# A transformer layer with sorted experts: the expert numbers' register load in four parts, a first group of three blocks, and a new order on every engine

### What is the reference?

```python
def attn(x):
    q = jnp.einsum('bsd,ed->bse', x, w_q) + b_q
    k = jnp.einsum('bsd,ed->bse', x, w_k) + b_k
    v = jnp.einsum('bsd,ed->bse', x, w_v) + b_v
    attn = jax.nn.softmax(jnp.einsum('bqd,bkd->bqk', q, k) * scaling, axis=-1)
    out = jnp.einsum('bqk,bkd->bqd', attn, v)
    return jnp.einsum('bsd,ed->bse', out, w_out) + b_out

def ffn(x):
    logits = x @ gate_w.T
    top_v, sel = jnp.max(logits, axis=-1), jnp.argmax(logits, axis=-1)
    rw = jax.nn.sigmoid(top_v)
    for e in range(8):
        xs = x * (rw * (sel == e))[:, None]
        out = out + (xs @ w_up[e].T) * jax.nn.silu(xs @ w_gate[e].T) @ w_down[e].T

x = x + attn(layernorm(x))
x = x + ffn(layernorm(x))
```

### Which lines change?

The four parts of the change are these. `GROUPS` becomes (3, 4, 4, 4) in place of (4, 4, 4, 3). The 15 expert numbers are written in four pieces and loaded into registers by four loads, later in TensorE's list. GpSimd weighs each batch's rows as soon as its count has been taken, and computes the inverse deviations of batches 4 and 5 ahead of the scatters. The lists of TensorE, VectorE and ScalarE are reordered throughout, and most steps get another PSUM bank: on TensorE the dense experts of batch 5 now come ahead of the sorted groups, and `count` comes behind the attention of batch 5. The diff, cut to its core, with the second half of TensorE's list in full:

```diff
--- before.py
+++ after.py
-GROUPS = (4, 4, 4, 3)
+GROUPS = (3, 4, 4, 4)
...
+            routing_constants()
             sort_constants()
-            routing_constants()
...
             count_earlier(0)
+            weigh_rows(0)
+            count_earlier(1)
+            weigh_rows(1)
+            count_earlier(2)
+            weigh_rows(2)
             inverse_std2(3)
-            count_earlier(1)
-            count_earlier(2)
-            weigh_rows(0)
-            weigh_rows(1)
+            inverse_std2(4)
+            inverse_std2(5)
             count_earlier(3)
-            weigh_rows(2)
             weigh_rows(3)
-            inverse_std2(4)
             scatter_rows(0)
             scatter_rows(1)
-            inverse_std2(5)
             scatter_rows(2)
...
-                nc.vector.tensor_scalar(gate_at[:, 0:BLOCKS], block_expert[:, :], float(EXPERTS - 1), float(HIDDEN),
-                                        ALU.min, ALU.mult).then_inc(blocks_ready, 1)
+                for g in range(len(GROUPS)):
+                    last = nc.vector.tensor_scalar(gate_at[:, 4 * g:4 * g + GROUPS[g]], block_expert[:, blocks_of(g)],
+                                                   float(EXPERTS - 1), float(HIDDEN), ALU.min, ALU.mult)
+                last.then_inc(blocks_ready, 1)
...
-            def load_experts():
-                pe.wait_ge(blocks_ready, 1)
-                pe.wait_ge(down_by_expert_in, 16)
-                found = [pe.alloc_register(f"gate_of_block{j}") for j in range(BLOCKS)]
-                pe.load(found, gate_at[0:1, 0:BLOCKS])
+            def load_experts(g):
+
+                if g == 0:
+                    pe.wait_ge(blocks_ready, 1)
+                    pe.wait_ge(down_by_expert_in, 16)
+                found = [pe.alloc_register(f"gate_of_block{FIRST_OF[g] + k}") for k in range(GROUPS[g])]
+                pe.load(found, gate_at[0:1, 4 * g:4 * g + GROUPS[g]])
...
-                                            slot_xs_t[:, j, :], gate_up[:, :, bass.ds(gate_of[j], HIDDEN)],
+                                            slot_xs_t[:, j, :], gate_up[:, :, bass.ds(gate_of[k], HIDDEN)],
...
-                                            down_by_expert[:, bass.ds(2 * gate_of[j], D)], start=True, stop=True)
+                                            down_by_expert[:, bass.ds(2 * gate_of[k], D)], start=True, stop=True)
...
+            pe.wait_ge(chosen_done, 2)
+            value(4, 5)
+            value(5, 6)
+            turn_probs(4, 4)
+            pe.wait_ge(chosen_done, 3)
+            turn_probs(5, 0)
+            warm_up(1, 7)
+            attend(4, 7)
+            pe.wait_ge(x_mid_done, 4)
+            attend(5, 3)
+            pe.wait_ge(xm_by_vector, 4)
+            turn_xm(3, 5)
             query(6, 6)
             query(7, 4)
-            pe.wait_ge(xm_by_vector, 4)
-            turn_xm(3, 3)
-            value(5, 2)
-            turn_probs(4, 1)
-            logits(3, 7)
-            scores(5, 0)
-            pe.wait_ge(chosen_done, 3)
-            attend(4, 5)
-            scores(6, 3)
+            logits(3, 0)
+            scores(6, 2)
+            scores(7, 1)
+            pe.wait_ge(x_mid_done, 5)
+            value(6, 7)
+            pe.wait_ge(x_mid_done, 6)
+            value(7, 3)
+            pe.wait_ge(xm_by_vector, 5)
+            turn_xm(4, 5)
             count(6)
-            scores(7, 4)
-            turn_probs(5, 1)
-            value(6, 2)
-            value(7, 7)
-            pe.wait_ge(x_mid_done, 5)
-            attend(5, 5)
-            pe.wait_ge(xm_by_vector, 5)
-            turn_xm(4, 0)
-            gate_of = load_experts()
-            logits(4, 1)
-            turn_probs(6, 2)
-            turn_probs(7, 6)
-            attend(6, 7)
-            attend(7, 0)
-            turn_xs(4, 3)
-            turn_unrouted(4, 5)
             pe.wait_ge(xm_by_vector, 6)
             turn_xm(5, 4)
-            warm_up(1, 2)
-            gate_and_up(4, 0, 2)
-            gate_and_up(4, 1, 1)
-            gate_and_up(4, 2, 6)
-            gate_and_up(4, 3, 7)
-            logits(5, 0)
-            warm_up(1, 5)
-            down_first(4, 5)
+            logits(4, 0)
+            logits(5, 7)
+            warm_up(1, 3)
+            turn_probs(6, 3)
+            warm_up(2, 5)
+            attend(6, 5)
+            turn_unrouted(4, 4)
+            turn_probs(7, 2)
+            turn_unrouted(5, 6)
+            warm_up(1, 3)
+            turn_xs(4, 3)
+            attend(7, 0)
+            gate_and_up(4, 0, 1)
+            turn_xs(5, 7)
+            gate_and_up(4, 1, 4)
+            gate_and_up(4, 2, 5)
+            gate_and_up(4, 3, 2)
+            gate_and_up(5, 0, 6)
+            gate_of0 = load_experts(0)
+            gate_of1 = load_experts(1)
+            gate_of2 = load_experts(2)
+            gate_and_up(5, 1, 3)
+            gate_of3 = load_experts(3)
+            gate_and_up(5, 2, 0)
+            gate_and_up(5, 3, 7)
             pe.wait_ge(xm_by_vector, 7)
-            turn_xm(6, 3)
-            warm_up(1, 4)
+            turn_xm(6, 1)
+            pe.wait_ge(xm_by_vector, 8)
+            turn_xm(7, 4)
+            turn_slots(0, 5)
+            down_first(4, 2)
+            down_first(5, 6)
+            slot_gate_and_up(0, 3, gate_of0)
+            turn_slots(1, 0)
+            turn_slots(2, 1)
             logits(6, 4)
-            pe.wait_ge(xm_by_vector, 8)
-            turn_xm(7, 2)
-            turn_unrouted(5, 1)
-            logits(7, 6)
-            turn_unrouted(6, 3)
-            turn_xs(5, 0)
-            down_rest(4, 5)
-            turn_slots(0, 2)
-            turn_unrouted(7, 4)
-            turn_xs(6, 7)
-            turn_xs(7, 6)
-            turn_slots(1, 1)
-            pe.wait_ge(y_done, 1)
-            slot_gate_and_up(0, 5, gate_of)
-            turn_slots(2, 3)
-            slot_gate_and_up(1, 2, gate_of)
-            turn_slots(3, 4)
-            slot_gate_and_up(2, 1, gate_of)
+            pe.wait_ge(hid_done, 8)
+            logits(7, 7)
+            slot_gate_and_up(1, 5, gate_of1)
             turn_slot_hidden(0, 0)
-            slot_gate_and_up(3, 3, gate_of)
-            turn_slot_hidden(1, 5)
-            slot_down(0, 7, gate_of)
-            turn_slot_hidden(2, 6)
-            slot_down(1, 4, gate_of)
-            turn_slot_hidden(3, 2)
-            gate_and_up(5, 0, 0)
-            gate_and_up(5, 1, 1)
-            slot_down(2, 5, gate_of)
-            slot_down(3, 3, gate_of)
+            slot_gate_and_up(2, 3, gate_of2)
+            turn_slots(3, 1)
+            slot_down(0, 4, gate_of0)
+            turn_slot_hidden(1, 7)
+            turn_xs(6, 0)
+            down_rest(4, 2)
+            slot_gate_and_up(3, 5, gate_of3)
+            slot_down(1, 1, gate_of1)
             pe.wait_ge(slot_y_done, 1)
-            gate_and_up(5, 2, 7)
-            gate_and_up(5, 3, 6)
-            pe.wait_ge(slot_y_done, 2)
-            gate_and_up(6, 0, 4)
-            gate_and_up(6, 1, 2)
-            pe.wait_ge(hid_done, 5)
-            gate_and_up(6, 2, 0)
+            turn_xs(7, 4)
+            turn_slot_hidden(2, 3)
+            down_rest(5, 6)
+            turn_slot_hidden(3, 7)
+            slot_down(2, 2, gate_of2)
+            turn_unrouted(6, 0)
+            turn_unrouted(7, 1)
+            slot_down(3, 5, gate_of3)
+            gate_and_up(6, 0, 3)
+            pe.wait_ge(xs_lo_ready, 4)
+            gate_and_up(6, 1, 4)
+            pe.wait_ge(y_done, 2)
+            gate_and_up(6, 2, 6)
+            gate_and_up(6, 3, 7)
+            gate_and_up(7, 0, 0)
             pe.wait_ge(slot_y_done, 3)
-            gate_and_up(6, 3, 5)
-            pe.wait_ge(hid_done, 6)
-            gate_and_up(7, 0, 1)
+            gate_and_up(7, 1, 2)
+            gate_and_up(7, 2, 1)
             pe.wait_ge(slot_y_done, 4)
-            gate_and_up(7, 1, 3)
-            pe.wait_ge(hid_done, 7)
-            gate_and_up(7, 2, 7)
-            pe.wait_ge(hid_done, 8)
-            gate_and_up(7, 3, 6)
-            down_last(7, 0, 4, 2)
-            down_first(5, 0)
-            down_last(7, 1, 4, 2)
-            down_rest(5, 0)
-            down_last(7, 2, 4, 2)
-            down_first(6, 5)
-            down_last(7, 3, 4, 2)
-            down_rest(6, 5)
+            gate_and_up(7, 3, 5)
+            down_last(7, 0, 3, 4)
+            down_first(6, 6)
+            down_last(7, 1, 3, 4)
+            down_rest(6, 6)
+            down_last(7, 2, 3, 4)
+            down_last(7, 3, 3, 4)
```

More of the change, by code:

```diff
@@ L533, in _ @@
             keep_xn(0, 4)
+            keep_xn(1, 5)
             round_weights()
[L535 to L539, removed]
-            keep_q(2, 4)
[L541 to L552, removed]
+            keep_xn(2, 6)
+            keep_q_bias(2)
+            keep_q(0, 7)
+            keep_q(1, 0)
+            keep_q(2, 4)
+            exponents(0, 5)
+            exponents(1, 1)
+            keep_vo(0, 2)
+            keep_vo(1, 7)
+            keep_probs(0, 0)
```

(276 more changed lines are left out.)

101 lines of the change are left out of this document (16 added, 85 removed).

### What did one profiled run look like?

One profiled execution on the slowest core, in us unless ns is written; L12 is line 12 of the kernel. 1 busy time (PEld: TensorE's weight loads), 2 busy tenths in 40 slices (PEclk: granted clock), 3 DMA queues, 4 the chain that ended last, 5 costly groups with the idle time before them and its releaser, 6 DMA issues.

```text
span 91.2 us, 1883 instructions
## 1 busy us (share of the span) xinstructions
PE 79.3 (87%) x598; PEld 73.4 (80%) x598; DVE 63.9 (70%) x258; ACT 47.1 (52%) x136; POOL 44.4 (49%) x75
## 2 busy tenths in 40 slices
PE   3997968999988999998389799799999999999910
PEld 3996756899777889987379799599999999999900
DVE  4072799878979994899744879862975779885310
ACT  0501258499889879636870443588874334450000
POOL 6743309900035455473787883000003777877780
PEclk9999999999999999999975999999999999999999
DMA  1879939960000000000231333996000100111221
GB/s 27 268 205 344 167 108 343 315 167 0 0 0 0 0 4 7 0 0 0 70 106 58 117 117 61 296 363 210 0 0 7 29 29 29 54 31 44 80 72 44
DMA packets 9609, 8.60 MB, mean 94 GB/s; under 512 B 877, under 2 KB 8945, under 8 KB 9600
## 3 DMA queue, kind: packets, MB, share of 16 engines
q1 hardware_dynamic: 8304, 6.57, 24.6%
q0 software_dynamic: 864, 1.58, 5.2%
q10 hardware_dynamic: 432, 0.33, 1.3%
HBM read 4.40 MB, written 4.53 MB: 98 GB/s over the span
## 4 chain that ended last, share of the span: by engine, by line
PE 51%; issue 12%; POOL 11%; DMA 10%; DVE 7%; ACT 2%; POOLq 2%; SPq 1%; DVEq 0%; ACTq 0%
POOL out_x L361 11%; DMA x_all<-in_x 10%; PE bank L1111 9%; PE bank L1094 8%; PE bank L1066 4%; PE bank L1075 4%; PE bank L1087 4%; PE bank L1212 4%; PE bank L1123 4%; PE bank L1102 3%; PE bank L1162 2%; PE bank L1205 2%; POOLq L50 2%; ACT xm_t L475 1%; DVE rows L732 1%
## 5 line engine op out<-in xcount | busy, mean ns | idle before, releaser
L361 POOL DMA_INDIRECT out_x<-slot_y,slot_rows x15 | 14.7, 977 | 18.5 <-DVE slot_y L886 14.2
L505 ACT ACTIVATE tanh_g<-bank 128x256 f32<-128x256 f32 x16 | 6.1, 384 | 9.3 <-PE bank L1153 9.3
L1111 PE MATMUL bank<-vo,probs_t 128*128 128x128 f32 x64 | 10.0, 315 | 0.6 <-ACT probs_t L461 0.3
L1151 PE MATMUL bank<-xs_hi,gate_up_lo 128*128 128x256 f32 x32 | 10.4, 325 | 0.0
L1111 PEld LDWEIGHTS bank<-vo,probs_t 128*128 128x128 f32 x64 | 9.3, 225 | 1.3 <-DVE rows L732 0.7
L1033 PE MATMUL bank<-ident 128*128 128x128 f32 x48 | 8.7, 338 | 1.6 <-POOL ident L273 1.6
L352 POOL DMA_INDIRECT sorted_rows<-rows,slot x8 | 8.1, 1016 | 3.5 <-issue 2.0
L1033 PEld LDWEIGHTS bank<-ident 128*128 128x128 f32 x48 | 7.9, 250 | 1.6 <-POOL ident L273 1.6
L1152 PE MATMUL bank<-xs_lo,gate_up_hi 128*128 128x256 f32 x32 | 9.0, 280 | 0.0
L1153 PE MATMUL bank<-xs_hi,gate_up_hi 128*128 128x256 f32 x32 | 8.9, 279 | 0.0
L453 ACT ACTIVATE probs<-bank,neg_max 128x256 f32<-128x256 f32 x16 | 7.4, 474 | 2.7 <-DVE neg_max L721 2.7
(11 more groups left out here) (150 smaller groups left out, 203.8 us busy)
## 6 DMA issues: line engine op xcount, KB each, us to landing
sorted_rows<-blank SPq DMA_DIRECT2D x1, 1927.5 KB, 8.5
slot_rows<-sorted_rows SPq DMA_DIRECT2D x3, 514.0 KB, 5.5
x_all<-in_x SPq DMA_DIRECT2D x2, 256.0 KB, 5.6
x_all<-in_x SPq DMA_DIRECT2D x1, 512.0 KB, 9.0
gate_up<-in_gate_up_t SPq DMA_DIRECT2D x1, 512.0 KB, 10.0
out_x<-y_all SPq DMA_DIRECT2D x4, 128.0 KB, 2.0
slot_rows<-sorted_rows SPq DMA_DIRECT2D x1, 385.5 KB, 6.4
attn_sb<-in_attn_w ACTq DMA_DIRECT2D x1, 257.5 KB, 3.8
```

What stands on the lines that cost most here:

```text
L361: nc.gpsimd.indirect_dma_start(out=out_rows, out_offset=bass.IndirectOffsetOnAxis(ap=slot_rows[:, j, TOKEN].bitcast(I32), axis=0), in_=slo ...
L1111: last = nc.tensor.matmul(banks[b][:, cols(t)], probs_t[:, i % DEEP, j, cols(t)], vo[:, i, j, :], start=(j == 0), stop=(j == BT - 1))
L1151: nc.tensor.matmul(half, w_lo, xs_hi[:, d, :], start=(which == 1), stop=False)
```

### How fast was the old version?

| | before |
|---|---|
| time, median of 3 runs | 94.03 us (92.86 to 94.12) |
| the profiled execution's own time | 92.97 us |
| its span in the profile | 91.2 us |
| TensorE busy | 79.3 us (87%) |
| VectorE busy | 63.9 us (70%) |
| ScalarE busy | 47.1 us (52%) |
| GpSimd busy | 44.4 us (49%) |
| GpSimd's 15 scatters of the output (L361) | 14.7 us busy, 977 ns each |
| GpSimd's 8 scatters of the rows (L352) | 8.1 us busy, 1016 ns each |
| loads of the sorted rows (SyncE) | 5.5 us median from issue to landing |
| stores of the dense results (SyncE) | 2.0 us median from issue to landing |

### What was predicted before the run?

GpSimd's 15 output scatters after the first down product bound the end: 68.3 - 0.1 + 22.9 = 91.1 us of span, no change, as later rows swallow TensorE's gain. Predicted time 94.0 us, range 91.6 to 96.8.

### Faster or slower?

Slower: a run takes 1.6% more time than it did.

The changed kernel takes 95.28 us in the median of 10 runs (94.56 to 96.57), the kernel before 93.63 us in 10 runs (92.83 to 94.99): a ratio of 1.016 with a 95% interval of 1.011 to 1.022. It is slower by 1.6%.

What follows compares the result with a forecast made beforehand.

Steps and rivals of the forecast that it cites:

- the forecast of no change: Whole kernel: span 91.1 us, no change; chances 0.44 within 2%, 0.26 faster and 0.30 slower by over 2%.
- GpSimd's 15 output scatters set the end: Kernel's end: from the first group's down product at 68.3 us, scatters of about 1.28 us; span ends 22.9 us later.
- the forecast's 22.9 less 0.14 us: After the first down product: 22.9 us to the span's end, less 0.14 us saved in VectorE's add by the three-block group.
- The count moves by 3.3 us: TensorE's count: behind one more attend, scores, two values and turns, about 3.3 us; from 39.3 to about 42.6 us.
- The scatters get back 1.2 us: GpSimd's eight row scatters: about 1.2 us regained, since no inverse deviations are done between them.
- The loads of the rows go at 57.3 us and the first rows land at 61.2 us: Sorted rows' load: issued at about 57.3 us, before 55.24; landing at about 61.2 by the fastest load's 3.9 us.
- From the rows to the first down product are 7.1 us: TensorE's list from the rows' landing to the first down product's end: 7.1 us of products, ending at 68.3 us.
- By TensorE alone the turn of the rows could come at 58 to 59 us: TensorE: sorted rows' turn, 60.85 us before, could come at 58 to 59; waiting two to three us swallows the gain.
- The strongest other way: Wait for rows: low clock behind it adds 1.7 us, median landing time 1.6 us; 97 us, slower.
- The split of the register load may cost as much again: TensorE's single register load, about 1.9 us of standstill, is removed; the split load may cost as much elsewhere.

Runs made afterwards that it cites:

- the first group finished first: Changed kernel with the first sorted group's down product ahead of the turn of the third group's rows, down_rest(4) between, ScalarE's and VectorE's lists matching: 96.55 us, ratio 1.032.

### Why the prediction missed the time

The prediction was 94.0 us and no change. The kernel took 95.28 us against 93.63 us before and is 1.6% slower, with a 95% interval of 1.1% to 2.2%. The time lies in the range given (91.6 to 96.8 us); the forecast of no change failed.

The main cause of the loss: the count of the sorted tokens moved behind more of TensorE's work, so GpSimd's scatters of the rows start later and the loads of the sorted rows go some 4 us later, and TensorE stands still until they land. When TensorE was fed with blank features read early, so that it never waited for the rows, the changed kernel took 92.06 us instead of 95.28, and the kernel before, treated in the same way, 92.96 instead of 93.63. As ratios to the kernel before, these are 0.983 instead of 1.016, and 0.991 instead of 1. So the wait costs the changed kernel 3.3% (3.1 us) and the kernel before at most 0.9% (0.8 us), which is 2.4% (2.2 us) more, and without it the new order is 0.8% (0.7 us) faster than the old. These three make up the 1.6% by the way they are worked out; what they show is that the whole loss, and more, goes with the wait. Both these runs multiply zeros for the sorted batches, so whatever zeros save is in both.

That the count's place makes the wait is shown by the changed kernel with the sort brought forward: its scatters started 1.5 us earlier and it took 94.03 us, ratio 1.007, about 0.9 of the 1.5 us back.

Point by point:

- **GpSimd's 15 output scatters set the end, and the span ends 22.9 us after the first group's down product.** Right. In the changed kernel with one register load in place of four, that product ended at 70.5 us and the span was 93.2 us, 22.7 us later, as the forecast's 22.9 less 0.14 us.
- **The count moves by 3.3 us.** Right in kind, and mis-sized. Measured from the first turn of batch 0's normalised features on TensorE (9.73 us before, 8.99 us after), the count came 29.4 us later before and 33.9 us later after: 4.5 us. TensorE was busy for 27.4 us of the one stretch and 31.1 us of the other, and stood still for 2.0 and 2.8 us. So 3.7 us are products and 0.8 us new waits, such as 1.0 us for the turned features of a batch (0.2 us before); the forecast had 3.3 us of products and no waits.
- **The scatters get back 1.2 us.** Nearly right: from first to last start 9.2 us, against 10.2 us before.
- **The loads of the rows go at 57.3 us and the first rows land at 61.2 us.** This is the step that failed. With one register load, whose profile begins like that of before to 0.2 us, the loads went at 59.4 us and the first rows were in at 62.5 us (59.2 and 62.4 us in the changed kernel's own profile). Of the 2.1 us by which the loads missed, 1.4 us are the start of the first scatter (4.7 us later than before, not 3.3), 0.2 us the scatters, and 0.5 us the last scatter, which took 3.05 us from its start to the loads against 2.55 us before (3.75 us in the changed kernel's own profile). The first rows then landed in about 3.0 us and not in 3.9; the forecast took the time of four blocks (514.0 KB), and the first group has three now (385.5 KB). The Trainium skill, page "DMA: Bandwidth & Descriptors", section "Anatomy of one DMA — SWDGE (gpsimd) path", gives a DMA from GpSimd a fixed cost of about 2 us, most of it until the write is confirmed. The shortest landing of these scatters in the kernel before, 2.4 us, agrees; what is added above that isn't constant.
- **From the rows to the first down product are 7.1 us.** Mis-sized: 8.0 us with one register load, and 7.3 us where TensorE never waited for rows. The forecast looked at the first group's load alone. The third group's rows are turned ahead of the first down product, and their load landed at 65.64 us, 5.3 us after its issue. Together, rows 1.3 us late and 0.9 us more from there make the span of 93.2 us where 91.1 us was forecast.
- **By TensorE alone the turn of the rows could come at 58 to 59 us; it waits there 2 to 3 us, which swallows its gain.** The size of the wait came out right (2.9 us in the changed kernel's profile, 2.3 us with one register load), but in part by luck: the rows were 1.3 us later than forecast, and TensorE was ready 1.4 to 2.4 us later, at about 60.4 us. Where it never waited for rows it still came to their turn only at 60.2 us, as it stood still for 0.9 us for the norms of batches 6 and 7, which GpSimd computes behind the late scatters. So TensorE's gain up to this point was about 0.5 us and not 2 to 3, and the wait cost far more than that.
- **The strongest other way (the rows land late and the clock falls behind the wait, 97 us).** It happened in part: the profiled execution had the clock at 0.52 for 4.7 us and took 96.59 us. But with one register load the profiled execution kept its clock at 1.00 there and still took 95.06 us. The late rows are enough for the loss.
- **The split of the register load may cost as much again.** In the changed kernel the split does not matter: with one load in the same late place it took 95.46 us. In the kernel before, all else as it was, the late split load gave 94.05 us, ratio 0.997, no change: TensorE stood still for 1.1 us behind the loads, and a stretch at 0.52 of the clock followed, 5.5 us later than before.

Two attempts to make the rows alone late in the kernel before (96.83 and 100.06 us) delayed norms that GpSimd computes between or behind the scatters, so they do not give the price of the rows. The 0.7 us that the kernel before gained when it was freed of the wait are hardly a wait for rows: in the profiled executions the gain was there by 50 us, 5 us before the loads were issued. What stays open is why the last scatter and the third load take as long as they do, and what the first group of three blocks is worth alone.

### What carries over to other kernels?

A step that looks small (here two short products that count tokens) can be the head of the longest chain: count, slots, eight scatters at 1.28 us apiece, a landing, a load. Before reordering, follow that chain with all its links to where the busiest engine needs the data, and compare the two arrival times. Where several loads are issued together, take the last one that the critical step has to wait for, not the first; and to find what a wait costs, feed the waiting engine from an earlier buffer rather than delay the producer, since a delay also holds up whatever else stands in the producer's list.

### What was not expected of the hardware?

- The same register load costs different times by where it stands. One load of fifteen numbers held TensorE for 1.93 us where its work ahead had run out. Behind several dense products, the gap from one product to the next was 0.4 to 0.5 us, whether for one load of 15 or for three loads of 11 in all. Behind the first dense product of batch 4 it was 1.1 us; and in the same place, with the product ahead at the low clock and 1.6 us long instead of 1.0 us, it was 0.4 us. Product and gap make 2.0 us in both, so as an estimate from these three the loads take some 2 us and run beside the products already queued.
- A wait does not decide the clock by itself. In the changed kernel a wait of 2.9 us was followed by 0.52; with the first group finished first, a wait of 1.6 us by 0.55; with one register load a wait of 2.1 us by 1.00; and in the kernel before one of 1.9 us by 0.54, from 1.9 us after its end.
- Loads of the same size took different times to land: the third group's took 5.29 us with one register load and 6.66 us with the sort brought forward, where all four loads were issued 2 us earlier.
